# Attention keys and queries of head groups 1 to 3 projected once and spread to strips by 0/1 products

## The edit

Group 0 is made as before, but its strips of the weights are loaded ahead of the other groups'. For groups 1 to 3, GpSimd packs the 8 features of all 16 heads out of `w_k` and `w_q` into `w_all`, one float32 product each projects all 128 features, ScalarE rounds the result and VectorE forms the rest (`parts`). Two float32r products with 0/1 matrices (`pick_hi`, `pick_lo`) then put part and rest into the threefold strips of a group, and ScalarE, or VectorE for the queries of group 1, copies the bank out; for keys that copy adds the two constant rows. The bias comes once more through four small transfers (`b_heads`). All step tables were written anew; only those of the attention's start are shown.

```diff
-SHIFT = [9, 17, 25, 33, 43, 50, 57, 66]
-SHIFTED = [10, 16, 26, 32, 43, 50, 56, 65]
-WEIGHTED = [[22, 24, 24, 24],
...
-AT = {"k1": 0, "k1_hi": 0, "k1_sum": 2, "q1": 0, "q1_hi": 2, "q1_sum": 15, "k2": 4, "k2_hi": 8, "k2_sum": 5, "q2": 6,
-      "q2_hi": 11, "q2_sum": 7, "k3": 9, "k3_hi": 13, "k3_sum": 12, "q3": 12, "q3_hi": 15, "q3_sum": 16, "bo": 0,
-      "bo_sum": 5, "conv": 10, "tap0": 11, "tap1": 11, "tap2": 15, "tap3": 17, "tap4": 21, "tap5": 24, "tables": 23,
-      "z0": 29, "z0_end": 30, "z0_tanh": 32, "z0_gate": 34, "z1": 34, "z1_end": 35, "z1_tanh": 41, "z1_gate": 42,
-      "p": 44, "p_end": 48, "scan": 48, "res": 51, "res_sum": 54, "s_turn": 56, "s_tok": 56, "u0": 0, "u1": 3,
-      "v": 0, "u0_sb": 0, "u1_sb": 5, "v_sb": 3, "k1_whole": 1, "q1_whole": 7}
...
+SHIFT = [11, 20, 26, 34, 43, 49, 57, 67]
+SHIFTED = [12, 20, 26, 36, 43, 50, 57, 68]
...
+AT = {"k1": 2, "q1": 2, "k2": 3, "q2": 4, "k3": 13, "q3": 6, "bo": 1, "bo_sum": 0, "conv": 12, "tap0": 8, "tap1": 12,
+      "tap2": 14, "tap3": 16, "tap4": 22, "tap5": 24, "tables": 24, "z0": 28, "z0_end": 30, "z0_tanh": 30, "z0_gate":
+      32, "z1": 35, "z1_end": 37, "z1_tanh": 39, "z1_gate": 42, "p": 44, "p_end": 48, "scan": 48, "res": 52,
+      "res_sum": 52, "s_turn": 57, "s_tok": 57, "u0": 0, "u1": 3, "v": 0, "u0_sb": 0, "u1_sb": 8, "v_sb": 3, "k1_sb":
+      0, "q1_sb": 1, "k2_sb": 3, "q2_sb": 4, "k3_sb": 14, "q3_sb": 13, "keys": 0, "queries": 0, "keys_hi": 0,
+      "queries_hi": 0, "keys_lo": 0, "queries_lo": 0}
...
-FILL = [5, 6, 6, 8, 12, 13, 14, 17, 19, 20]
...
-POOL_AT = {"rest_k1": 0, "rest_q1": 1, "heads1": 2, "pieces0": 3, "heads2": 3, "conv0": 4, "shifted0": 5, "conv1": 5,
...
+FILL = [6, 11, 8, 7, 9, 10, 15, 17, 13, 15]
+QUERIES_ON_VECTOR = [True, True, False, False]
...
+POOL_AT = {"heads1": 0, "pieces0": 3, "heads2": 1, "conv0": 4, "shifted0": 7, "conv1": 6, "pieces1": 9, "conv2": 7,
+           "heads3": 9, "conv3": 9, "shifted1": 10, "pieces2": 11, "conv4": 12, "conv5": 12, "shifted2": 15, "heads4":
...
-GA_USES = ["xT_0", "xT_1", "k0", "k1", "k2", "k3", "z0", "z1", "p", "res", "s_turn",
...
+GA_USES = ["xT_0", "xT_1", "k0", "keys", "k1", "k2", "k3", "z0", "z1", "p", "res", "s_turn",
            "turn4_0", "logits1_0", "turn4_1", "logits1_1"]
-GB_USES = ["q0", "q1", "q2", "q3",
+GB_USES = ["q0", "queries", "q1", "q2", "q3",
...
+ONES = ["strips", "all"]
+OWN = ["product", "sum"]
+PICK_HI = [0, HD]
+PICK_LO = [2 * HD, 0]
...
             sp.dma_start(half(x_all, 0), half(xr, 0)).then_inc(x_in[0], 16)
-            sp.dma_start(w_k[:], d["w_k"]).then_inc(w_key, 16)
+            sp.dma_start(w_k[:, 0:1], d["w_k"][:, 0:1]).then_inc(w_key, 16)
             sp.dma_start(vec[:], d["vec"]).then_inc(w_vec, 16)
+            sp.dma_start(w_k[:, 1:NG], d["w_k"][:, 1:NG]).then_inc(w_rest, 16)
             sp.dma_start(w_in0[:], d["w_in0"]).then_inc(w_in, 16)
             sp.dma_start(w_v[:], d["w_v"]).then_inc(w_val, 16)
+            by_head = d["vec"].rearrange("(r q) c -> r q c", q=32)
+            for g in range(NG):
+                sp.dma_start(b_heads[32 * g:32 * (g + 1)], by_head[:, 0:HD, V["bq"]:V["bq"] + 2 * NG]).then_inc(w_rest, 16)
...
+            def project(ps, uses, name, i):
+
+                pe.wait_ge(packed, i + 1)
+                pe.wait_ge(uses.read, uses.start(name))
+                pe.matmul(ps[:], w_all[:, i, :], xT[:], start=True, stop=True).then_inc(uses.made, 1)
+
+            def pick(ps, uses, name, i, g):
+
+                pe.wait_ge(consts.sem, consts.after("pick_lo"))
+                pe.wait_ge(uses.read, uses.start(name))
+                hi, lo = PICK_HI[i] + P * (g - 1), PICK_LO[i] + P * (g - 1)
+                pe.matmul(ps[:], pick_hi[:, hi:hi + P], parts[:, 2 * i, :], start=True, stop=False)
+                pe.matmul(ps[:], pick_lo[:, lo:lo + P], parts[:, 2 * i + 1, :], start=False, stop=True).then_inc(uses.made, 1)
...
+                if s == AT["keys"]:
+                    project(ps_a, ga, "keys", 0)
+                if s == AT["queries"]:
+                    project(ps_b, gb, "queries", 1)
                 for g in range(1, NG):
                     if s == AT[f"k{g}"]:
-                        stack(ps_a, ga, f"k{g}", w_k, g)
+                        pick(ps_a, ga, f"k{g}", 0, g)
                     if s == AT[f"q{g}"]:
-                        stack(ps_b, gb, f"q{g}", w_q, g)
+                        pick(ps_b, gb, f"q{g}", 1, g)
...
-            act.dma_start(w_q[:], d["w_q"]).then_inc(w_query, 16)
+            act.dma_start(w_q[:, 0:1], d["w_q"][:, 0:1]).then_inc(w_query, 16)
+            act.dma_start(w_q[:, 1:NG], d["w_q"][:, 1:NG]).then_inc(w_rest, 16)
 
             def stack(uses, name, ps, k, mask, bias):
 
                 act.wait_ge(uses.made, uses.full(name))
-                if k >= 2:
-                    act.wait_ge(*((ga.read, ga.full(f"k{k // 2 - 1}")) if k % 2 == 0 else (gb.read, gb.full(f"q{k // 2 - 1}"))))
-                a.activation(stack_a[:, k % 2, :], ps[:], ACT.Identity, bias=bias, scale=mask).then_inc(stack_hi, 1)
-
-            def stack_whole(ps, uses, name, bias):
-
-                if name == "q1":
-                    act.wait_ge(ga.read, ga.full("k1"))
-                a.activation(stack_f, ps[:], ACT.Identity, bias=bias).then_inc(stack_full, 1)
+                a.activation(stack_a[:, k, :], ps[:], ACT.Identity, bias=bias, scale=mask).then_inc(stack_hi, 1)
+
+            def rounded(uses, name, ps, i):
+
+                act.wait_ge(b_made, len(OWN))
+                act.wait_ge(uses.made, uses.full(name))
+                a.activation(parts[:, 2 * i, :], ps[:], ACT.Identity, bias=b_all[:, 1 - i:2 - i]).then_inc(part_hi, 1)
+
+            def keys(g):
+
+                act.wait_ge(ones_made, len(ONES))
+                act.wait_ge(ga.made, ga.full(f"k{g}"))
+                a.activation(ks[:, g, :], ps_a[:], ACT.Identity, bias=ones5[:, 4:5]).then_inc(ga.read, 1)
+
+            def queries(g):
+
+                act.wait_ge(gb.made, gb.full(f"q{g}"))
+                a.copy(qs[:, g, :], ps_b[:]).then_inc(gb.read, 1)
...
-                if s == AT["k1_whole"]:
-                    stack_whole(ps_a, ga, "k1", col("bk", 1))
-                if s == AT["q1_whole"]:
-                    stack_whole(ps_b, gb, "q1", col("bq", 1))
+                if s == AT["keys_hi"]:
+                    rounded(ga, "keys", ps_a, 0)
+                if s == AT["queries_hi"]:
+                    rounded(gb, "queries", ps_b, 1)
...
-                    if s == AT[f"k{g}_hi"]:
-                        stack(ga, f"k{g}", ps_a, 2 * g, col("mk"), col("mbk", g))
-                    if s == AT[f"q{g}_hi"]:
-                        stack(gb, f"q{g}", ps_b, 2 * g + 1, col("mq"), col("mbq", g))
+                    if s == AT[f"k{g}_sb"]:
+                        keys(g)
+                    if s == AT[f"q{g}_sb"] and not QUERIES_ON_VECTOR[g]:
+                        queries(g)
...
+            def rest(uses, ps, i):
+
+                dve.wait_ge(part_hi, i + 1)
+                v.scalar_tensor_tensor(out=parts[:, 2 * i + 1, :], in0=ps[:], scalar=b_all[:, 1 - i:2 - i], in1=parts[:, 2 * i, :].bitcast(F32),
                                        op0=ALU.add, op1=ALU.subtract).then_inc(uses.read, 1)
...
+            dve.wait_ge(w_ident, 16)
+            v.tensor_reduce(ones5[:, 0:4], ident[:].rearrange("p (r q) -> p r q", q=32)[:, :, KS:KS + 2], AX, ALU.add).then_inc(ones_made, 1)
+            dve.wait_ge(ones_made, 1)
+            v.tensor_reduce(ones5[:, 4:5], ones5[:, 0:4], AX, ALU.add).then_inc(ones_made, 1)
+            stack(ga, ps_a, 0, ks, col("bk", 0))
+            stack(gb, ps_b, 1, qs, col("bq", 0))
+            dve.wait_ge(w_rest, 16 * 6)
+            v.tensor_tensor(b_own[:], b_heads[:].rearrange("p (i g) -> p i g", g=NG), wide("strip1", NG).unsqueeze(1).broadcast_to([P, 2, NG]),
+                            ALU.mult).then_inc(b_made, 1)
+            dve.wait_ge(b_made, 1)
+            v.tensor_reduce(b_all[:], b_own[:], AX, ALU.add).then_inc(b_made, 1)
             for s in range(END):
                 if s < ITEMS * NI:
                     maximum(s)
-                for g in range(2, NG):
-                    if s == AT[f"k{g}_sum"]:
-                        stack(ga, f"k{g}", ps_a, 2 * g, ks, g, col("bk", g))
-                    if s == AT[f"q{g}_sum"]:
-                        stack(gb, f"q{g}", ps_b, 2 * g + 1, qs, g, col("bq", g))
+                if s == AT["keys_lo"]:
+                    rest(ga, ps_a, 0)
+                if s == AT["queries_lo"]:
+                    rest(gb, ps_b, 1)
+                for g in range(1, NG):
+                    if s == AT[f"q{g}_sb"] and QUERIES_ON_VECTOR[g]:
+                        dve.wait_ge(gb.made, gb.full(f"q{g}"))
+                        v.tensor_copy(qs[:, g, :], ps_b[:]).then_inc(gb.read, 1)
...
+            p.memset(pick_hi[:].bitcast(F32), 0.0)
+            p.memset(pick_lo[:].bitcast(F32), 0.0).then_inc(consts.sem, 1)
```

(100 more changed lines are left out.)

## The computation

```python
        qkv = x @ wi.T + bi
        q, k, v = jnp.split(qkv, 3, axis=-1)
...
        scores = jnp.einsum('bhqd,bhkd->bhqk', q, k) / jnp.sqrt(jnp.asarray(hd, x.dtype))
        attn = jax.nn.softmax(scores, axis=-1)
        o = jnp.einsum('bhqk,bhkd->bhqd', attn, v)
```

## The kernel as it stood

| | before |
|---|---|
| median of 3 runs | 180.19 us (179.03 to 198.91) |
| profiled execution, span of the slowest core | 177.1 us |
| PE busy | 167.7 us (95%), 1166 matmul records |
| DVE busy | 135.1 us (76%) |
| ACT busy | 101.4 us (57%) |
| POOL busy | 73.2 us (41%) |
| chain of waits, share on PE | 83% |
| granted TensorE clock, mean of the slowest core | 0.998 |

### One profiled run, no edit

How to read it: one execution, slowest core, us unless ns; L and a number is a source line. 1 busy time by engine, 2 the same in 40 slices (tenths; PEclk the granted TensorE clock), 3 DMA queues, 4 the chain that set the end, 5 groups by cost and what they waited for, 6 DMA issues and landing times.

```text
span 177.1 us, 3557 instructions; the slowest of 8 cores (176.3 to 177.1 us)
## 1 busy us (share of the span) xinstructions
PE 167.7 (95%) x1166; PEld 126.5 (71%) x1166; DVE 135.1 (76%) x398; ACT 101.4 (57%) x213; POOL 73.2 (41%) x91
## 2 busy tenths in 40 slices
PE   7899999999999999998999999999999999999980
PEld 6443455555546655664678999899899999999970
DVE  1435699968489798883427988979999788999884
ACT  2157665875657677779898674655445424243420
POOL 5402769999995799955000152010210820000000
PEclk9999999999999999999999999999999999999999
DMA  5899996000000000000000000000000000000100
GB/s 97 212 253 339 304 350 239 4 0 6 0 4 0 0 4 0 0 0 4 0 2 0 4 2 0 4 0 0 0 4 2 4 0 0 4 4 0 30 4 30
DMA packets 4176, 8.44 MB, mean 48 GB/s; under 512 B 807, under 2 KB 3006, under 8 KB 3774
## 3 DMA queue, kind: packets, MB, share of 16 engines
q1 hardware_dynamic: 3598, 7.75, 14.5%
q10 hardware_dynamic: 560, 0.46, 1.1%
HBM read 7.94 MB, written 0.26 MB: 46 GB/s over the span
## 4 chain that ended last, share of the span: by engine, by line
PE 83%; DVE 6%; DMA 5%; ACT 3%; issue 2%; ACTq 1%; DVEq 0%
PE bank L504 11%; PE bank L486 10%; PE bank L516 9%; PE bank L726 9%; PE bank L613 7%; DMA w_q<-in_w_q 5%; PE bank L711 4%; PE bank L713 4%; PE bank L712 4%; PE bank L455 3%; PE bank L469 3%; PE bank L597 2%; PE bank L464 2%; PE bank L598 2%; PE bank L599 2%
## 5 line engine op out<-in xcount | busy, mean ns | idle before, releaser
L1025 DVE TENSOR_REDUCE nm<-bank 128x1 f32<-128x512 f32 x64 | 42.4, 686 | 10.1 <-PE bank L486 9.7
L504 PE MATMUL bank<-qx,ks 128*128 128x512 f32 x64 | 31.3, 497 | 0.6 <-ACT probs L825 0.6
L825 ACT ACTIVATE probs<-bank 128x512 f32<-128x512 f32 x44 | 25.7, 601 | 10.5 <-PE bank L504 10.2
L920 ACT ACTIVATE gel<-bank,vec 128x256 f32<-128x256 f32 x34 | 16.1, 474 | 26.5 <-PE bank L713 25.8
L486 PE MATMUL bank<-ks,qm 128*128 128x512 f32 x56 | 24.3, 436 | 0.4
L1363 POOL TENSOR_SCALAR rstd<-mv 128x2 f32<-128x2 f32 x8 | 2.1, 267 | 42.9 <-DVE mv L1007 42.9
L726 PE MATMUL bank<-fc,a 128*128 128x128 f32 x120 | 18.5, 276 | 0.6 <-DVE acc L1280 0.5
L504 PEld LDWEIGHTS bank<-qx,ks 128*128 128x128 f32 x64 | 11.9, 188 | 9.9 <-issue 5.1
L1410 POOL TENSOR_TENSOR qx<-qs,vec 128x512 fp32r<-128x512 f32 x16 | 16.9, 1074 | 3.9 <-DVE qs L1032 3.9
L1280 DVE SCALAR_TENSOR_TENSOR acc<-bank,comb,acc 128x128 f32<-128x128 f32 x60 | 18.1, 343 | 0.3 <-PE bank L726 0.2
L613 PE MATMUL bank<-w,hz 128*128 128x128 f32 x128 | 17.3, 279 | 0.3 <-ACT hz L878 0.2
(11 more groups left out here) (226 smaller groups left out, 386.3 us busy)
## 6 DMA issues: line engine op xcount, KB each, us to landing
w<-in_w SPq DMA_DIRECT2D x2, 1024.0 KB, 12.0
fc<-in_fc SPq DMA_DIRECT2D x1, 1920.0 KB, 15.7
fc<-in_fc SPq DMA_DIRECT2D x1, 960.0 KB, 17.9
rows<-in_rows SPq DMA_DIRECT2D x1, 512.0 KB
w_k<-in_w_k SPq DMA_DIRECT2D x1, 256.0 KB, 4.8
w_q<-in_w_q ACTq DMA_DIRECT2D x1, 256.0 KB, 8.0
w_dt<-in_w_dt SPq DMA_DIRECT2D x1, 256.0 KB, 6.9
sfc<-in_sfc SPq DMA_DIRECT2D x1, 256.0 KB, 9.9
```

Source lines behind the costliest of these rows:

```text
L504: pe.matmul(ps_t[j % 2][:], ks[:, g, kt * P:(kt + 1) * P], qx[:, n % 2, 2 * rp:2 * rp + 2, :], start=True, stop=True).then_inc(t_made, 1)
L825: a.activation(prob(j), ps_t[j % 2][:], ACT.Exp, scale=SCALE).then_inc(exp_done, 1)
L920: a.activation(gel[:, k % RING, :], ps_g[k % RING][:, 0:SH], ACT.Gelu, bias=bias).then_inc(gelu_done, 1)
L1025: v.tensor_reduce(nm[:, n % 2, t, r:r + 1], ps_m[i % 2][:], AX, ALU.max, negate=True).then_inc(s_read, 1)
```

## Measured

Slower: a run takes 1.5% more time than it did.

The changed kernel takes 182.07 us (median of 4 runs, 181.98 to 183.07). Against the kernel before, 179.34 us in the same comparison, the ratio is 1.015 (95% interval 1.010 to 1.020): slower by 1.5%, about 2.7 us. Runs in a slower state of the chip (196 us and more, and two of 182.48 and 183.93 us) are left out of every ratio and median from here on; the 180.19 us in the table of the kernel before is a median with one of 198.91 us in it. The profiled execution took 183.07 us, with a span of 181.3 us on its slowest core, 6.

A forecast was written before the change was run, and what follows sets the result against it. The prediction took TensorE, nearly always busy from 10 to 30 us, as the bound. Gains of 0.7 and 0.4 us, about 1.1 off 180.2, gave 179.1; it predicted 179.0 us, range 176.3 to 182.0.

The forecast's parts named there:

- Outside the attention's start the change only moves steps, and I give that nothing.: All of the kernel outside the attention's start: steps are only moved there, which was counted as 0 us.
- Net on TensorE: 0.7 us less.: Attention's start: six float32 products removed (about 5.2 us), two float32 (1.7) and twelve 0/1 products (2.8) added.
- the case of dearer 0/1 products: Attention's start, TensorE: a 0/1 product not following closely takes 0.46 us instead of 0.23, and the 0.7 us gain is gone.
- It can start 0.4 us earlier.: Attention's start: first query product, at 9.79 us when w_q lands, could follow the key product ending at about 9.41 us.
- the second busiest engine: From 10 to 30 us: VectorE was put second behind TensorE, with 5.25 and 9.02 us busy per 10 us.
- The way to the other side: Before the first maxima (12.67 us): transfers for VectorE and packed weights landing 3 us late give 183 us; no separate chance.

## Review

### Why the prediction was wrong

**The main cause of the slowdown.** The reordering moved 7.0 us of GpSimd work (three rests of `w1`, a scaling of `fc2`, a residual), which had run between 51 and 79 us, to 82 to 89 us, where VectorE runs the router on 8 elements at a time. VectorE operations with two SBUF inputs then took 0.46 to 1.37 us instead of 0.17, and the chain from the router's first reduction to the attention output behind it took 6.6 us instead of 2.9. TensorE waited 2.1 us in one piece for that output and was busy for 5.11 of 8 us instead of 8.00. On five of eight cores its granted clock fell at the end of this stop, on the slowest from 1.00 to 0.83 and 0.74; on the three that kept 1.00 the last exponential started only 0.8 to 2.1 us earlier than on those five, so the stop itself is the larger part. Moving that work early again, with the other engines' steps unchanged, took the kernel from 182.07 to 177.63 us (ratios to the kernel before 1.015 and 0.988); reads of the same place in time that feed nothing brought it back to 181.57; fills that read nothing left it at 177.60. The Trainium skill, "SBUF — State Buffer", section "Who interferes with whom", says that a VectorE instruction with two SBUF inputs contends with a GpSimd instruction that reads SBUF, and not with one that only writes it. These runs agree in both halves: 0.81 to 0.95 us where an idle read was running, 0.17 beside fills.

**"Outside the attention's start the change only moves steps, and I give that nothing."** This is the step that failed, and in both directions. With the new projection and the old steps the kernel takes 179.88 us; with the new steps and GpSimd's work kept early, 177.63. By their ratios to the kernel before, 0.998 and 0.988, those steps gain 1.0%, about 1.8 us; with GpSimd's part as the change has it the ratio is 1.015, so they cost 1.7%, about 3.1 us. The whole measured difference came from the part that I gave zero. The kernel before had shown what was at stake: one of its router operations, on 8 elements with two SBUF inputs, took 0.60 us beside GpSimd work where its like took 0.17.

**"Net on TensorE: 0.7 us less."** The prediction took six float32 products away (5.2 us) and put two float32 and twelve 0/1 products in (4.5 us). This is mis-sized; it was about nothing. I took 0.23 us for each 0/1 product. On the chain four of five pairs took 0.66 or 0.67 us (0.43 for the first product, 0.24 for the second) and one 0.47, together 3.14 us; with a sixth like them that is 3.8, and with 1.91 for the two float32 products 5.7 us. The six that went were a little dearer too: five of them stand on the chain of the kernel before with 4.68 us, so six are about 5.6. The prediction named the case of dearer 0/1 products and still put the best one into the sum. The new projection with the old steps shows the rest: ratio 0.998, with 1.001 inside the interval, where 1.1 us would have been 0.994; and the mean span of its cores is 0.6 us longer than in the kernel before.

**"It can start 0.4 us earlier."** This was the first query product, which had waited for its weights. The term is right in size and worth nothing at the end. The query product starts at 9.14 us instead of 9.79, the first maximum 0.42 us earlier on the mean of the cores. But the first exponential is 0.41 us later and the ninth at the same time (36.23 for 36.28): from 22.9 us the chain runs through GpSimd's spreading of the queries. In the kernel before, too, the chain left TensorE before the first exponential, for VectorE from 25.1 to 28.6 us:

```profile
25.69 0.41 DVE qs L1032
26.10 1.20 DVE nm L1025 x2
27.30 0.66 DVE ks L1019
```

So by both chains a gain on TensorE before 22 us has other engines' work between it and the first exponentials. The prediction also read VectorE as the second busiest engine; from 10 to 20 us that was ScalarE, with 6.83 us to VectorE's 5.25. Nothing in its sum hung on this.

**The way to the other side.** The rival that the prediction named was that the small scattered transfers land late, hold up the first maxima by 3 us and make 183 us. The direction came true, the reason did not: GpSimd packs the weights at 9.30 us, as soon as the last of these transfers has landed, and the first maximum is not late. The slowdown came from 70 us further on. That the measured time is near 183 us is luck.

**The range.** 182.07 us lies just above its end at 182.0. With every step table rewritten on all engines, and that part given nothing, 3 us upward were too few.

### What to carry to other kernels

When a change moves GpSimd work, look at what VectorE does in the place where it lands: each operation of a chain of tiny ones with two SBUF inputs can be held until a GpSimd operation that reads SBUF ends, so 0.17 us became 1.37. Put such work beside VectorE operations with one input, or use GpSimd there for fills only: in the kernel before, none of the 64 reductions for the score maxima, which read PSUM, took over 0.70 us, though much of GpSimd's work ran beside them. Read a "reordered" change as a list of what now runs beside what, not as neutral; and compare traces by the start of the same instruction all the way along, since a gain of 1.8 us at 78 us hid behind a loss of 4.4 us between the 57th and the last exponential.

### What was not expected of the hardware

- In these runs the hold is per instruction, and only operations with a second SBUF input show it. Beside 5.8 us of GpSimd reads, reductions on VectorE stayed at 0.16 us and a reciprocal elsewhere at 0.20, while neighbours with two SBUF inputs took 0.81 to 0.95 us; beside 7.05 us of GpSimd memsets none moved from 0.17. Each held operation ended within 0.03 us of the GpSimd instruction's end.
- One stop of TensorE can cost twice. On the three cores of the changed kernel whose clock stayed at 1.00 through it, spans were 178.8 us; on the other five the granted clock fell to between 0.83 and 0.96 from 84 to 92 us, and the spans were 179.6 to 181.3. The time of the kernel is that of its slowest core.
- A single-pass product of 512 columns took 0.43 us on the chain behind a maxima product of 24 rows and 0.24 right behind one of its kind.
